# First score stacks loaded in 36 pieces in order of use instead of 12

## The diff under test

Group 0's stacks are loaded by `load_first` instead of 12 calls of `load_rows`. It issues, in this order: six transfers with the first 512 queries of all four heads (64 KB each, one for each set of 16 partitions); for each head six transfers with that head's keys (64 KB each); six transfers with the other 1536 queries (192 KB each). The first queries count on a semaphore of their own, each head's keys on another, and only the last six on the old one. In pass 0 the first unit waits for the first queries and head 0's keys, and the first unit of every later head for that head's keys. Pass 1 waits for the rest of the queries. The counts awaited for the later groups are adapted by `loaded`.

```diff
--- before.py
+++ after.py
@@ -852,6 +852,8 @@
     ident_s = sem("ident")
     one_s = sem("one")
     stack_s = sem("stack")
+    first_q_s = sem("first_q")
+    first_k_s = [sem(f"first_k{j}") for j in range(QUAD)]
     v_s = [sem(f"v{p}") for p in range(4)]
     score_s = sem("score_ready")
     exp_s = sem("exped")
@@ -865,6 +867,11 @@
     ctx_s = sem("ctx_ready")
     ctx_out_s = sem("ctx_out")
     LOADS = len(Q_PART) * 2 * 16
+    FIRST = len(Q_PART) * 16
+
+    def loaded(g):
+        return g * LOADS + FIRST
+
     ROWS = PARTS * QUAD * 16
     PLACES = (3, 7, 13)
 
@@ -905,13 +912,31 @@
                 dst = stack[HD * r:HD * (r + 1), bass.ds(at, SLOT)].rearrange("p (j t) -> p j t", j=QUAD)
                 sp.dma_start(dst, src).then_inc(stack_s, 16)
 
+            def load_first():
+
+                def rows_of(r, which):
+                    rows = ((Q_PART, K_PART)[which][r] * 2 + which) * D
+                    src = qk_dram[0:1, rows:rows + QUAD * HD, :].rearrange("b (j d) t -> d (b j) t", d=HD)
+                    dst = (q_stack, k_stack)[which][HD * r:HD * (r + 1), 0:SLOT].rearrange("p (j t) -> p j t", j=QUAD)
+                    return dst, src
+                for r in range(len(Q_PART)):
+                    dst, src = rows_of(r, 0)
+                    sp.dma_start(dst[:, :, 0:CH], src[:, :, 0:CH]).then_inc(first_q_s, 16)
+                for j in range(QUAD):
+                    for r in range(len(Q_PART)):
+                        dst, src = rows_of(r, 1)
+                        sp.dma_start(dst[:, j:j + 1, :], src[:, j:j + 1, :]).then_inc(first_k_s[j], 16)
+                for r in range(len(Q_PART)):
+                    dst, src = rows_of(r, 0)
+                    sp.dma_start(dst[:, :, CH:SEQ], src[:, :, CH:SEQ]).then_inc(stack_s, 16)
+
             def load_spaced(g, m, qc, places):
 
                 at = (g % RING) * SLOT
                 if not isinstance(g, int):
                     at = sp.snap(at)
                 if qc == 0 and places[0] == PLACES[0]:
-                    wait(sp, stack_s, g * LOADS)
+                    wait(sp, stack_s, loaded(g - 1))
                 for place in places:
                     sp.wait_ge(score_s, m * (KB * 2) + place * 2)
                     load_rows(g, qc * len(PLACES) + PLACES.index(place), at)
@@ -938,8 +963,7 @@
                 dst = ctx_dram[bass.ds(m // QC, 1), :, bass.ds((m % QC) * CH, CH)].rearrange("g p t -> (g p) t")
                 sp.dma_start(dst, ctx_sb[:, :]).then_inc(ctx_out_s, 16)
 
-            for piece in range(LOADS // 16):
-                load_rows(0, piece, 0)
+            load_first()
             for piece in range(4):
                 load_v(0, piece)
             store_rows(0)
@@ -1037,6 +1061,14 @@
                 slot, at = slot_of(n), slot_of(n) + (n % QC) * CH
                 return [(n, place, slot, at) for place in range(first, end) if place != TURN or not (isinstance(n, int) and n == 0)]
 
+            def await_first(place):
+
+                pair, piece = divmod(place - (place > TURN), KP)
+                if place == 0:
+                    pe.wait_ge(first_q_s, FIRST)
+                if pair % TT == 0 and piece == 0:
+                    pe.wait_ge(first_k_s[pair // TT], FIRST)
+
             def users(todo, count):
 
                 while count and todo:
@@ -1045,8 +1077,10 @@
                         turn(n)
                     else:
                         count -= 1
-                        if place == 0:
-                            pe.wait_ge(stack_s, (n // QC + 1) * LOADS)
+                        if n == 0:
+                            await_first(place)
+                        elif place == 0:
+                            pe.wait_ge(stack_s, loaded(n // QC))
                         unit(n, place, slot, at)
 
             def step(m):
```

## What the kernel has to compute

```python
q = apply_rope(proj(Wq, bq)); k = apply_rope(proj(Wk, bk)); v = proj(Wv, bv)
scores = jnp.einsum('bhqd,bhkd->bhqk', q, k) * 16 ** -0.5
attn = softmax(scores, axis=-1)
ctx = jnp.einsum('bhqk,bhkd->bhqd', attn, v)
return ctx.transpose(0, 2, 1, 3).reshape(4, 2048, 256) @ Wo.T + bo
```

## Where the time went without the edit

| | before |
|---|---|
| median of 3 executions | 4063.53 us |
| the profiled execution | 4061.91 us |
| its span | 4059.1 us |
| its mean granted TensorE clock | 0.978 |
| busy: TensorE, VectorE, ScalarE | 3863.0, 3504.8, 2581.4 us |
| VectorE on line 1139 (4096 maxima) | 2550.5 us busy, 178.3 us idle before them |

### Profiler output for the unedited kernel

One profiled execution on the slowest core, in us unless ns is written; L12 is line 12 of the kernel. 1 busy time (PEld: TensorE's weight loads), 2 busy tenths in 40 slices (PEclk: granted clock), 3 DMA queues, 4 the chain that ended last, 5 costly groups with the idle time before them and its releaser, 6 DMA issues. The chain is left out here.

```text
span 4059.1 us, 119823 instructions
## 1 busy us (share of the span) xinstructions
PE 3863.0 (95%) x48128; PEld 2222.9 (55%) x48128; DVE 3504.8 (86%) x6453; ACT 2581.4 (64%) x3018; POOL 568.0 (14%) x971
## 2 busy tenths in 40 slices
PE   7998997699999999999999999999999999799999
PEld 6777776144444444444444444444444444388888
DVE  6888887699999999999999999999999999267775
ACT  4444442077777777777777777777777777555444
POOL 3566666200000000000000000000000000011111
PEclk9999998599999999999999999999999999899999
DMA  2333232421111111111111111111111000121121
GB/s 97 105 101 104 95 115 80 72 42 33 31 36 33 32 34 31 36 33 32 34 31 36 33 32 35 31 36 33 32 35 31 23 18 10 40 71 64 62 67 37
DMA packets 160140, 196.05 MB, mean 48 GB/s; under 512 B 22304, under 2 KB 122272, under 8 KB 159776
## 3 DMA queue, kind: packets, MB, share of 16 engines
q1 hardware_dynamic: 159776, 190.31, 17.8%
HBM read 113.98 MB, written 75.50 MB: 47 GB/s over the span
## 5 line engine op out<-in xcount | busy, mean ns | idle before, releaser
L1139 DVE TENSOR_REDUCE b_maxes<-b_banks 128x1 f32<-128x512 f32 x4096 | 2550.5, 683 | 178.3 <-PE b_banks L1012 66.3
L1112 ACT ACTIVATE b_probs<-b_banks 128x1024 f32<-128x1024 f32 x2048 | 1984.2, 1021 | 771.8 <-PE b_banks L1069 766.1
L1012 PE MATMUL b_banks<-b_k_stack,b_q_stack 96*32 96x512 bf16 x16384 | 1496.5, 385 | 56.7 <-DMA b_k_stack<-qk_dram 40.4
L1069 PE MATMUL b_banks<-b_q_stack,b_k_stack 99*32 99x512 bf16 x16384 | 1271.1, 380 | 2.3 <-ACT b_probs L1112 2.3
L1029 PE MATMUL b_banks<-b_probs,b_v 128*32 128x512 f32 x8192 | 1072.9, 593 | 0.6 <-ACT b_probs L1112 0.6
L1012 PEld LDWEIGHTS b_banks<-b_k_stack,b_q_stack 96*32 96x32 bf16 x16384 | 485.1, 95 | 931.9 <-issue 376.5
L1069 PEld LDWEIGHTS b_banks<-b_q_stack,b_k_stack 99*32 99x32 bf16 x16384 | 488.9, 97 | 405.5 <-ACT b_probs L1112 21.7
L990 POOL TENSOR_TENSOR b_shift_parts<-b_shift,b_one 128x16 bf16<-128x16 f32 x64 | 14.2, 222 | 2629.2 <-DVE b_shift L1142 2629.2
L1029 PEld LDWEIGHTS b_banks<-b_probs,b_v 128*32 128x32 f32 x8192 | 273.6, 111 | 182.6 <-ACT b_probs L1112 1.6
L192 PE MATMUL a_banks<-w_w_hi,a_hT_hi 128*128 128x256 f32 x512 | 147.2, 288 | 4.4 <-DVE a_hT_lo L320 4.1
L192 PE MATMUL c_banks<-w_w_hi,c_hT_hi 128*128 128x256 f32 x512 | 146.3, 286 | 2.1 <-issue 2.1
(11 more groups left out here) (171 smaller groups left out, 4179.4 us busy)
## 6 DMA issues: line engine op xcount, KB each, us to landing
qk_dram<-a_parts SPq DMA_DIRECT2D x16, 1536.0 KB, 5.9
b_q_stack<-qk_dram SPq DMA_DIRECT2D x96, 256.0 KB, 4.2
b_k_stack<-qk_dram SPq DMA_DIRECT2D x96, 256.0 KB, 4.2
v_dram<-a_v_sb SPq DMA_DIRECT2D x16, 1024.0 KB, 4.3
b_v<-v_dram SPq DMA_DIRECT2D x64, 256.0 KB, 4.0
ctx_dram<-b_ctx_sb SPq DMA_DIRECT2D x64, 256.0 KB, 3.1
c_raw<-ctx_dram SPq DMA_DIRECT2D x16, 1024.0 KB, 5.1
b_q_stack<-b_shift_t SPq DMA_DIRECT2D x768, 1.0 KB
```

The source lines that it names most:

```text
L1012: last = pe.matmul(bank_of(place)[VW * c:VW * (c + 1), :], q_stack[0:SR, qat + VW * c:qat + VW * (c + 1)], k_stack[0:SR, kat:kat + CH], st ...
L1069: last = pe.matmul(banks[VW * c:VW * (c + 1), j, :], k_stack[:, kat + VW * c:kat + VW * (c + 1)], q_stack[:, qat:qat + CH], start=True, st ...
L1112: act.activation(probs[:, kb % 2, 2 * half:2 * half + 2, :], banks[:, 2 * half:2 * half + 2, :], ACT.Exp, scale=SCORE_SCALE).then_inc(exp_ ...
L1139: dve.reduce_max(maxes[:, pair, piece:piece + 1], bank_of(place), axis=X).then_inc(freed_s, 1)
```

## On the chip

New time over old: 0.9945, so faster.

The kernel after the change took 4046.13 us in the median of 5 executions (4040.6 to 4046.97), the kernel before, run beside it, 4068.38 us (4063.47 to 4070.76; 5 executions, the first three of which gave the median of 4063.53 us that the forecast starts from). The ratio is 0.9945, with a 95% interval of 0.993 to 0.9959: faster by 22 us, or 0.55%. The profiled execution after the change has a span of 4044.1 us.

A forecast was written before the change was run, and what follows sets the result against it. The prediction took the attention's start to be bound by a load, 3.1 MB awaited before the first unit. Starting that unit about 20 us earlier gave 4063.5 - 20 = 4043.5 us, range 4039 to 4052 us.

The forecast's parts named there:

- The load bounds the start, and its wait shrinks with the bytes: At the attention's start, the first unit needs 0.79 MB instead of 3.1 MB at 115 GB/s, starting about 20 us earlier.
- Issuing twelve transfers does not set the wait: Before the first unit, issuing does not delay that much: twelfth issue at 724.20 us, a few us to land.
- Small pieces might be slow: First stack loads: 64 KB pieces take 2.3 us like 256 KB ones, time 4072 us; chances: within 0.2% 0.07, slower 0.02.
- Later heads do not wait: In pass 0, a head's maxima last 10 us while its keys need 3.4 us of transfer.
- All that follows moves forward by the same amount: From pass 0's maxima through the shift to the first shifted step and everything after, all moves 20 us forward.
- The sum: Whole kernel: 4063.5 us less 20 us gives 4043.5 us, range 4039 to 4052 us.

## Review

### Why the prediction was right

**The cause of the gain.** The kernel got faster by 22 us (4068.38 to 4046.13 us) because the first unit of the attention waits for 0.79 MB instead of 3.1 MB. From the first issue of the stacks to the first unit 29.7 us passed before and 7.7 us after, in a stretch in which neither TensorE nor VectorE has other work. With the 36 pieces kept but all awaited together, the wait was 26.0 us and the time 0.9987 of before. With only the queries or only the keys split, 1.97 MB ahead of the first unit, it was 18.0 and 18.5 us and the time 0.9973 and 0.9963 of before. So 18.3 of the 21.9 us are bytes that are no longer waited for; the other 3.7 us are a faster rate of the 36 pieces, whether by their size or by their order is open.

**The load bounds the start, and its wait shrinks with the bytes.** Right. The forecast for the first unit was 8.8 us after the first issue (6.8 us of transfer at 115 GB/s and 2 us to start); it was 7.7. Two parts of it were read loosely. In the trace before the first bytes came within 1 us of the first issue; the rest of the 2 us went to about 0.3 MB of values that moved beside the 3.1 MB of stacks. And the transfer engines were not full at that rate: with all 36 pieces awaited they moved 134 GB/s over the whole wait.

**Issuing twelve transfers does not set the wait.** Right as far as faster issuing alone brought nothing, but it was closer than it had looked. In the trace after the change the transfer engines are busy for only 0.45 of the wait; the twelfth issue starts 5.3 us after the first, and a piece lands 2.2 to 2.4 us after its issue, which makes up the 7.7 us just as well as bytes over a rate. That both accounts come near one number is luck of this size of piece. With head 0's keys issued on a second queue at the same time the pieces took 4.2 to 5.4 us to land, and the wait was 8.5 us instead of 7.7, in part because keys of head 1 went beside them. The Trainium skill, in "DMA: Bandwidth & Descriptors", section "Issuing engines are not separate DMA queues", says that transfers of all issuing engines run on the same 16 transfer engines, so that a second issuer saves issue time only; the run with the second queue agrees, with no time saved at all.

**Small pieces might be slow.** This was the strongest way to lose, and it went the other way: the same 3.1 MB took 26.0 us in 36 pieces and 29.7 us in 12.

**Later heads do not wait.** Right: the 64 maxima of pass 0 take 38.58 us before and after the change, with the later heads' keys landing meanwhile.

**All that follows moves forward by the same amount.** This step was off, by 2.2 us. The shift of pass 0 and the first shifted step did move by as much as the first unit (all three by 17.3 us in the two spans, which is 21.9 less the 4.6 us by which the trace after the change reached the attention later). But in the first shifted step TensorE stands, with no releaser, for 3.4 us before and for 4.9 us after the change, in the midst of a unit, while the 3.1 MB of group 1 are loaded. After this idle time the granted clock was 0.79 over 8 us before the change and 0.65 over 8.6 us after it, so for a good part of them at the lower of its levels (1.2 GHz). The stretch from the first unit to the first copy of the context so grew from 106.1 to 108.4 us. With group 1's loads moved into pass 0 the stall was gone, that stretch took 100.1 us, and the kernel 4037.23 us (0.9929 of before). So these loads cause the stall. What TensorE waits for are its own instructions, by the timing in the traces: the transfer of 16 KB of instructions that was due about 10 us earlier is recorded at most 1.2 us after it stops, and it goes on 3.4 to 3.8 us after that record in all six kernels with the stall. The stall is 1.5 us longer in the trace after the change because this transfer came 1.2 us after TensorE had stopped, and in the trace before 0.1 us ahead of it. Why it came later there is open.

**The sum.** 4063.5 - 20 = 4043.5 us was forecast, 4046.13 us measured, inside the range of 4039 to 4052. The wait gave 21.9 us and the stall with its sequel took 2.2, 19.7 in all, well inside the 17 to 29 us that the interval of the ratio leaves. The last 2 us between that and the medians are below what the traces vary by outside the change: seven of them reached the attention between 718.9 and 723.5 us, in code that is the same in all. The kernel before had a median of 4063.53 us when the forecast was made and of 4068.38 us with two more executions; counted from either, the forecast is off by 2 to 3 us, less than the 6.4 us by which executions after the change differ, so that it came this near is in part luck.

### What to carry to other kernels

At the start of a phase nothing hides a load: order the transfers by first use and let the first work wait only for what it reads. The gain can be read from one trace, as the bytes that leave the first wait over the rate of that very load, as long as the later pieces land faster than they are used.

A burst of loads that is not urgent can cost most where an engine runs through many instructions per us, because their own transfer comes late behind the burst; look for the transfers of instructions in the view of transfers when an engine stands with no releaser. Moving such a burst into a stretch where the engine issues half as many instructions took another 8 us off in the trace here (6 us by the medians, with intervals that overlap). And before adding a second issuing queue, look whether the pieces land later when they are issued faster.

### What the runs showed of the hardware

**The busy share of the transfer engines is not their use.** In the attention's first stretch they moved 115 GB/s at a share of 1.03 with pieces of 256 KB, and 119 GB/s at a share of 0.45 with pieces of 64 KB. The same 64 KB pieces issued on two queues at once showed a share of 0.96 at 129 GB/s. So the share counts how long packets are under way, and they are under way longer when more are queued at once. A share of 0.45 did not mean that twice the rate could be had; 8% more was.

**Pieces to 16 partitions came at less than half the rate of those to 128.** All stack pieces write 16 partitions each. Waited for all together they came at 106 GB/s in 12 pieces and 121 GB/s in 36, with 141 GB/s in the best window. The values behind them, packets of 512 bytes to 128 partitions, ran at more than twice that. The view of transfers of the kernel before, over 3.6 us from 748.4 us on, slice by slice:

```profile
GB/s 290 302 290 296 273 296 296 296 279 290 284 290 313 279 290 284 290 307 285 279 296 273 313 296 273 302 273 256 222 80 46 11 0 0 0 0 0 0 0 0
```

The Trainium skill, in "SBUF — State Buffer", section "Door 1: The DMA port swizzle", says that the bandwidth depends on how many of 16 ports the written partitions reach; by its mapping 16 neighbouring partitions reach 4. With 435 GB/s for all 16, as the Trainium skill states in "DMA: Bandwidth & Descriptors", section "Where 436 GB/s comes from", 4 ports would give 109 GB/s, an estimate from these pages. The 106 GB/s of the twelve large pieces lie near it, the 141 GB/s of the best window well above it, with pieces for different partitions under way at once. No run here varied the partitions alone (the values also come in smaller packets and from another tensor), so that the ports are the cause is not shown.

**TensorE can be starved of instructions by loads of data.** The stall with no releaser, of 3.4 to 4.9 us, stood in all six traces in which 3.1 MB were loaded beside the first shifted step, and not in the one without. In those six the transfers of TensorE's instructions, 16 KB or about 260 instructions each, left a gap of 24.2 to 25.3 us, in which TensorE issued 505 and 510 instructions in the traces before and after the change, where without the loads one came every 7.7 to 9.4 us. That queue q8 carries TensorE's instructions is inferred from these counts.

**The phase ahead of the attention varies.** It took 718.9 us in two traces and 720.0 to 723.5 us in the other five. In the window from 14 to 52 us the granted clock was 1.00 in the trace before and 0.96 in the one after the change; the trace with one wait for all pieces had 1.00 there and still 723.4 us, so this window alone does not explain it. With one trace of each kernel it is open whether executions or programs differ.
